# Four chunks of a Mamba, attention and FFN block in one software pipeline, with the scan's spreads by DMA and attention in fp32

**Profile.** One profiled execution on the slowest core, in us unless ns is written; L12 is line 12 of the kernel. 1 busy time (PEld: TensorE's weight loads), 2 busy tenths in 40 slices (PEclk: granted clock), 3 DMA queues, 4 the chain that ended last, 5 costly groups with the idle time before them and its releaser, 6 DMA issues. The chain is left out here.

```text
span 622.8 us, 5898 instructions
## 1 busy us (share of the span) xinstructions
PE 448.3 (72%) x1770; PEld 164.2 (26%) x1780; DVE 467.2 (75%) x506; ACT 280.6 (45%) x431; POOL 182.0 (29%) x98
## 2 busy tenths in 40 slices
PE   4876476566656878988978566756566668989886
PEld 1321111111111244333543111111111123433335
DVE  5799868898895567666178997998888747866624
ACT  4665523223313533764728643323232145466573
POOL 3034555455543100000100454555455411000010
PEclk9976978677868889999999887878876789999998
DMA  5000000000000000000010000000000000000010
GB/s 217 0 1 1 1 0 1 1 0 1 0 0 1 1 0 2 2 0 15 20 38 0 1 0 1 0 0 1 0 1 0 1 1 1 1 1 2 1 35 34
DMA packets 1763, 5.89 MB, mean 9 GB/s; under 512 B 320, under 2 KB 320, under 8 KB 1600
## 3 DMA queue, kind: packets, MB, share of 16 engines
q1 hardware_dynamic: 1728, 5.47, 2.4%
HBM read 4.42 MB, written 1.05 MB: 9 GB/s over the span
## 5 line engine op out<-in xcount | busy, mean ns | idle before, releaser
L305 POOL TENSOR_TENSOR hc_sb<-state_sb,crep_sb 128x1024 f32<-128x1024 f32 x64 | 152.5, 2384 | 136.8 <-DVE state_sb L758 111.1
L436 ACT ACTIVATE decay_sb<-ps,nega_sb 128x512 f32<-128x512 f32 x128 | 85.1, 687 | 158.0 <-DVE state_sb L758 111.3
L1081 PE MATMUL ps<-hc_sb,c_sb 128*32 128x512 f32 x256 | 81.9, 740 | 45.6 <-POOL hc_sb L305 33.8
L721 DVE TENSOR_TENSOR ps<-ps,brep_sb 128x1024 f32<-128x1024 f32 x56 | 68.9, 1230 | 26.1 <-PE ps L1011 24.9
L758 DVE TENSOR_TENSOR_SCAN state_sb<-decay_sb,state_sb,ps 128x512 f32<-128x512 f32 x64 | 78.7, 1268 | 1.1
L1011 PE MATMUL ps<-delta_sb,c_sb 128*128 128x512 f32 x64 | 44.0, 824 | 31.4 <-ACT decay_sb L436 27.8
L1011 PE MATMUL ps<-du_sb,c_sb 128*128 128x512 f32 x64 | 48.9, 906 | 23.2 <-DVE ps L721 23.2
L815 DVE TENSOR_REDUCE negmax_sb<-ps 128x1 f32<-128x128 f32 (+7 forms) x64 | 45.8, 752 | 19.4 <-PE ps L1113 19.0
L758 DVE TENSOR_TENSOR_SCAN state_sb<-decay_sb,ps 128x512 f32<-128x512 f32 x48 | 56.0, 1207 | 0.8
L494 ACT ACTIVATE brep_sb<-ps 128x512 f32<-128x512 f32 (+3 forms) x96 | 41.4, 494 | 29.8 <-PE ps L1150 26.7
L316 POOL TENSOR_TENSOR delta_sb<-delta_sb,b_sb 128x512 f32<-128x512 f32 x4 | 4.2, 1038 | 164.1 <-DVE delta_sb L887 164.1
(11 more groups left out here) (160 smaller groups left out, 719.3 us busy)
## 6 DMA issues: line engine op xcount, KB each, us to landing
x_sb<-x SPq DMA_DIRECT2D x3, 512.0 KB, 3.7
w_sb<-wts SPq DMA_DIRECT2D x1, 1365.0 KB, 8.6
out<-decay_sb SPq DMA_DIRECT2D x4, 256.0 KB, 2.2
c_sb<-cst SPq DMA_DIRECT2D x1, 593.0 KB, 5.7
decay_sb<-convw SPq DMA_DIRECT2D x1, 512.0 KB, 6.8
w_sb<-wts SPq DMA_DIRECT2D x1, 314.5 KB, 6.0
b_sb<-b SPq DMA_DIRECT2D x1, 0.5 KB, 6.1
```

Source lines behind the costliest of these rows:

```text
L305: nc.gpsimd.tensor_tensor(hc_sb[:, slot:slot + 2, :], state_sb[:, st:st + 2, :], twice(crep_sb[:, c, ng, :]), ALU.mult).then_inc(S["hc_rea ...
L436: nc.scalar.activation(decay_sb[:, i % NDEC, :], bank(s), ACT.Exp, scale=nega_sb[:, col:col + 1]).then_inc(S["decay_ready"], 1)
L721: nc.vector.tensor_tensor(drive_at(k), banks(DU_BANK, 2), twice(brep_sb[:, c, ng, :]), ALU.mult).then_inc(S["drive_ready"], 1)
L1081: mm(bank(4 + c, rows=slice(32 * j, 32 * j + 32)), C("sum"), hc_sb[:, i % NHC, :], start=(ng == 0), stop=(ng == NG - 1)).then_inc(S["hc_su ...
```

**Starting point.**

| | us |
|---|---|
| time, median of 3 runs (lowest, highest) | 625.44 (623.15, 628.15) |
| profiled execution, its time | 624.57 |
| profiled execution, its span | 622.8 |
| DVE busy | 467.2 (75%) |
| PE busy | 448.3 (72%) |
| ACT busy | 280.6 (45%) |
| POOL busy | 182.0 (29%) |
| bytes moved by all DMAs | 5.89 MB |

**Reference program.**

```python
def mamba_block(x, ...):
    xn = rmsnorm(x, norm_m_w)
    x_ssm, z = jnp.split(xn @ in_proj_w.T, 2, axis=-1)
    x_ssm = silu(causal_conv4(x_ssm) + conv_b)
    ssm_p = x_ssm @ x_proj_w.T                      # B, C (16 each) and dt_raw
    delta = softplus(dt_raw @ dt_w.T + dt_b)
    h_t = exp(delta_t * A) * h_(t-1) + delta_t * B_t * x_t     # 256 x 16 states
    y_t = sum over states of h_t * C_t, + x * D_skip
    return x + (y * silu(z)) @ out_proj_w.T

def attention_block(h, ...):                        # 4 heads of 32, 2 kv heads, causal
    q, k, v = rmsnorm(h) @ q_w.T, ...
    h = h + softmax(q k^T / sqrt(32)) v @ o_w.T
    xn = rmsnorm(h)
    return h + (silu(xn @ gate_w.T) * (xn @ up_w.T)) @ down_w.T

x = layernorm(x + attention_block(mamba_block(x)))
x = layernorm(x + gelu(x @ w1 + b1) @ w2 + b2)
```

**Change tried.** The four chunks (two per sequence) go through one loop of 106 slots. In slot P each engine does its share of scan pair P (two tiles; 16 pairs a chunk), and between these it does steps of other chunks: generators `pre` (projection), `head` (out projection, q, k, v), `attend` and `tail` (FFNs and norms) yield the slot at which each of their steps is due. The scan ends with slot 64; attention of the last two chunks and the last two FFNs reach beyond it.

Delta, du, B and C are written to DRAM and read back by DMAs that repeat each row over the partitions, so `drep_sb`, `durep_sb`, `brep_sb` and `crep_sb` all stand in SBUF. The drive is a DVE product of two SBUF tiles, written to PSUM. Softplus and du are computed by POOL (four products and sums of 128 x 1024). Attention uses fp32 q and k directly, each head on its own 32 rows of PE; only the mask and the negative row maxima (as two bf16 parts) are added by bf16 matmuls. The softmax denominators come out of the weighted sum, by columns of ones next to v. The state at a chunk's end is kept in `carry_sb`, copied by POOL. Silu and Gelu are computed by ACT from their own tables.

```diff
-def build(nc, x, wts, cst, convw, b2, out):
+def build(nc, x, wts, cst, convw, b2, out, bc_dram, delta_dram, du_dram):
...
+NEVER = 10 ** 6
+SLOTS = 106
+PRE_AT = {1: 2.5, 2: 22.5, 3: 38.5}
+HEAD_AT = {0: 18, 1: 34, 2: 50, 3: 66}
+ATT_AT = {0: 23, 1: 39, 2: 60, 3: 74}
+TAIL_AT = {0: 43.5, 1: 59.75, 2: 74, 3: 95}
...
+def advance(stages, now):
+
+    for item in stages:
+        while item[0] <= now:
+            item[0] = next(item[1], NEVER)
+
...
+def pair_at(P):
+
+    k, p = P // PAIRS, P % PAIRS
+    return k, p // NG, p % NG
...
+        DRIVE, Y, P0, P1, S0, S1, V = 0, 2, 3, 4, 5, 6, 7
+        MAX_BANK = [S0, S1, V]
...
+            def bounce_delta(k):
+                sp.wait_ge(S["delta_ready"], k + 1)
+                sp.dma_start(delta_dram[k].rearrange("(h p) t -> p h t", h=NH), delta_sb[:, :, :]).then_inc(delta_bounced, 16)
...
+            def every_group(rows, first, step):
+
+                return bass.AP(rows.tensor, rows.offset + first * CT, [[step * CT, NS], [0 if step else CT, DS], [1, CT]])
...
+            def load_delta(k, pr):
+                U = 4 * k + pr
+                sp.wait_ge(delta_bounced, 16 * (k + 1))
+                if U >= NREP:
+                    sp.wait_ge(S["decay_ready"], 8 * (U - NREP + 1))
+                for e in range(2):
+                    sp.dma_start(drep_sb[:, U % NREP, e, :],
+                                 every_group(delta_dram[k], DS * (2 * pr + e), 0)).then_inc(drep_loaded[U % NREP], 16)
...
+                yield PRE_AT.get(k, 0) + 5.25
+                pool.wait_ge(S["expabs_ready"], k + 1)
+                if k:
+                    pool.wait_ge(du_bounced, 16 * k)
+                nc.gpsimd.tensor_scalar(du_sb[:, :, :], expabs_sb, 1.0, -1.0, ALU.add, ALU.add).then_inc(S["rounded"], 1)
+                pool.wait_ge(S["rounded"], k + 1)
+                nc.gpsimd.tensor_tensor(du_sb[:, :, :], du_sb[:, :, :], expabs_sb, ALU.subtract).then_inc(S["residue_ready"], 1)
+                pool.wait_ge(S["relu_ready"], 2 * k + 2)
+                pool.wait_ge(S["log1p_ready"], k + 1)
+                nc.gpsimd.tensor_tensor(delta_sb[:, :, :], delta_sb[:, :, :], log1p_sb, ALU.add).then_inc(S["softplus_ready"], 1)
+                pool.wait_ge(S["softplus_ready"], k + 1)
+                pool.wait_ge(S["residue_ready"], k + 1)
+                nc.gpsimd.tensor_tensor(delta_sb[:, :, :], delta_sb[:, :, :], du_sb[:, :, :],
+                                        ALU.subtract).then_inc(S["delta_ready"], 1)
+                pool.wait_ge(S["delta_ready"], k + 1)
+                nc.gpsimd.tensor_tensor(du_sb[:, :, :], delta_sb[:, :, :], xs_sb[:, k % 2, :, :],
+                                        ALU.mult).then_inc(S["du_ready"], 1)
+
...
+            def hc(P):
+                k, pr, ng = pair_at(P)
+                pool.wait_ge(S["state_ready"], 2 * P + 2)
+                if pr == 0:
+                    pool.wait_ge(crep_loaded[ng], 16 * (k + 1))
+                if P >= NHC // 2:
+                    pool.wait_ge(S["hc_summed"], 2 * P - NHC + 2)
+                st, slot = 2 * P % NST, 2 * P % NHC
+                nc.gpsimd.tensor_tensor(hc_sb[:, slot:slot + 2, :], state_sb[:, st:st + 2, :],
+                                        twice(crep_sb[:, ng, :]), ALU.mult).then_inc(S["hc_ready"], 1)
+                if k % NC == 0:
+                    p = P % PAIRS
+                    nc.gpsimd.tensor_copy(carry_sb[:, 2 * p:2 * p + 2],
+                                          state_sb[:, st:st + 2, CT - 1]).then_inc(S["carry_ready"], 1)
...
+                for u in range(2 * n):
+                    yield t + 1.25 + u / 2
+                    _, _, q0 = score_unit(k, u)
+                    act.wait_ge(S["scores_ready"], before + u + 1)
+                    if before + u >= NPT:
+                        act.wait_ge(S["pv_ready"], before + u + 1 - NPT)
+                    nc.scalar.activation(pt_sb[:, (before + u) % NPT, :, q0:CT], banks(S0, 2)[:, :, q0:CT],
                                          ACT.Exp).then_inc(S["probs_ready"], 1)
...
+            def decay(i):
+                P, s = i // 2, i % 2
+                _, pr, ng = pair_at(P)
+                U = P // 4
+                if P % 4 == 0 and s == 0:
+                    act.wait_ge(drep_loaded[U % NREP], 32 * (U // NREP + 1))
+                if i >= NDEC:
+                    act.wait_ge(S["state_ready"], i - NDEC + 1)
+                col = (2 * pr + s) * NG + ng
...
+                for n in range(max_units(k)):
+                    yield t + n / 4
+                    i, h, _, K = max_unit(k, n)
+                    dve.wait_ge(S["max_scores"], before + n + 1)
+                    nc.vector.tensor_reduce(mx_sb[:, n:n + 1], bank(MAX_BANK[n % 3], 0, K), AX.X,
+                                            ALU.max).then_inc(S["max_ready"], 1)
...
+            def drive(P):
+                k, pr, ng = pair_at(P)
+                U = P // 4
+                if P % 4 == 0:
+                    dve.wait_ge(durep_loaded[U % NREP], 32 * (U // NREP + 1))
+                if pr == 0:
+                    dve.wait_ge(brep_loaded[ng], 16 * (k + 1))
+                if P:
+                    dve.wait_ge(S["state_ready"], 2 * P)
+                nc.vector.tensor_tensor(banks(DRIVE, 2), durep_sb[:, U % NREP, :, :], twice(brep_sb[:, ng, :]),
+                                        ALU.mult).then_inc(S["drive_ready"], 1)
+
+            def scan(i):
+                P, s = i // 2, i % 2
+                k, _, _ = pair_at(P)
+                dve.wait_ge(S["decay_ready"], i + 1)
+                if s == 0:
+                    dve.wait_ge(S["drive_ready"], P + 1)
+                    if i >= NST:
+                        past = P - NST // 2
+                        dve.wait_ge(S["hc_ready"], past + 1)
+                        if past // PAIRS % NC == 0:
+                            dve.wait_ge(S["carry_ready"], past // PAIRS // NC * PAIRS + past % PAIRS + 1)
+                first = 0.0
+                if k % NC:
+                    col = 2 * (P % PAIRS) + s
+                    if s == 0:
+                        dve.wait_ge(S["carry_ready"], k // NC * PAIRS + P % PAIRS + 1)
+                    first = carry_sb[:, col:col + 1]
+                nc.vector.tensor_tensor_scan(state_sb[:, i % NST, :], decay_sb[:, i % NDEC, :], bank(DRIVE + s), first,
+                                             ALU.mult, ALU.add).then_inc(S["state_ready"], 1)
+
+            def finish_y(n):
+
+                k, h = n // NH, n % NH
+                dve.wait_ge(S["hc_summed"], PAIRS * (n + 1))
+                if h == 0 and k:
...
+            for slot in range(SLOTS):
+                if slot >= 10 and slot % 8 == 2 and slot <= ALL_PAIRS + 2:
+                    finish_y(slot // 8 - 1)
+                advance(stages, slot)
+                if slot < ALL_PAIRS:
+                    drive(slot)
+                advance(stages, slot + 0.25)
+                if slot < ALL_PAIRS:
+                    scan(2 * slot)
+                advance(stages, slot + 0.5)
+                if slot < ALL_PAIRS:
+                    scan(2 * slot + 1)
+                advance(stages, slot + 0.75)
 
         @block.tensor
         def _(pe):
...
+            def attend(k):
+                t, c, before, n = ATT_AT[k], k % NC, maxes_before(k), max_units(k)
+                pe_q = qk_sb[:, k % NQK, 0, :]
+                for m in range(n):
+                    yield t if m < 3 else t + 1 + (m - 3) / 4
+                    i, h, diagonal, K = max_unit(k, m)
+                    rows = slice(32 * h, 32 * h + 32)
+                    if m == 0:
+                        pe.wait_ge(S["qk_stored"], k + 1)
+                        if k:
+                            pe.wait_ge(S["h2_ready"], k)
+                    if m >= 3:
+                        pe.wait_ge(S["max_ready"], before + m - 2)
+                    kk = (k if diagonal else k - 1) % NQK
+                    b = MAX_BANK[m % 3]
+                    last = mm(bank(b, 0, K), pe_q[rows, 128 * i:128 * i + 128], qk_sb[rows, kk, 1, 0:K], start=True,
+                              stop=not diagonal)
+                    if diagonal:
+                        last = mm(bank(b, K - 128, K), identb[:, :], maskb[:, :], start=False, stop=True)
+                    last.then_inc(S["max_scores"], 1)
+                t += n // 4 + 1
...
+                def scores_t(u):
+                    g, j, q0 = score_unit(k, u)
+                    kk = (k - c + j // 4) % NQK
+                    if u == 0:
+                        pe.wait_ge(S["maxrows_stored"], k + 1)
+                    else:
+                        pe.wait_ge(S["probs_ready"], before + u)
+                    for e in range(2):
+                        h = 2 * g + e
+                        rows = slice(32 * h, 32 * h + 32)
+                        mm(bank(S0 + e, q0, CT), qk_sb[rows, kk, 1, 128 * (j % 4):128 * (j % 4) + 128], pe_q[rows, q0:CT],
```

(212 more changed lines are left out.)

1411 lines of the change are left out of this document (406 added, 1005 removed).

**Forecast.** The prediction took DVE to bound the scans and summed 45 us ahead of them, 396 us of scan stretch and 125 us behind to 566 us, against 625 us before. It predicted 565 us, 505 to 635 us with 8 chances in 10.

**Effect.** The edit cost 20.2% of the run time.

The pipelined kernel took 754.09 us (median of 4 runs, 747.62 to 755.78), the kernel before 626.8 us beside it: a ratio of 1.2021, with a 95% interval of 1.1928 to 1.2113. It is 20% slower. The profiled execution has a span of 752.5 us, and the mean granted clock of TensorE fell from 0.871 to 0.739.

A forecast was written before the change was run, and what follows sets the result against it.

The forecast's parts named there:

- DVE as the bound of the scan stretch: Scans beside other chunks' work: DVE's work, with its waits for POOL, sets the length of the stretch, 396 us.
- PE stays near as busy: Whole kernel: fp32 attention matmuls of about 1.1 us replace bf16 ones, the spreads leave PE, and its load barely changes.
- The end: Behind the last scan: the last two chunks' attention and the last FFN run unhidden, 125 us.
- The start: Ahead of the scans: loads, projection of one chunk and the bounce through DRAM take some 45 us.
- The wait of the drive for POOL: Each of 64 drives, now reading two SBUF operands, waits about half of POOL's 2.34 us, 77 us in all.
- The way to slower that the prediction named: Drives: each waits POOL's whole 2.34 us, 150 us in all, giving 640 us; slower by over 1% had chance 0.16.
- The sum for DVE winning each time: Drives in the scans: if DVE wins against POOL every time, the kernel takes about 500 us.

**Why the prediction was wrong.**

**What made the kernel slower.** The main cause is attention in fp32, its scores on 32 rows of PE. With q, k, v and the probabilities in bf16, and nothing else changed, the kernel took 672.2 us in place of 754.1: 82 us, against the 127 us that the change lost to the kernel before (626.8). Much of it is the clock: with the score matmuls on all 128 rows (the sum over heads in place of one head), still in fp32 and with as many columns, it took 723.4 us, the granted clock of the last chunk's scores went from 0.50 to 1.00, and an untouched pair of weighted sums from 1.98 to 1.08 us. (The clock's price is likely above these 31 us, since the two score matmuls of a pair no longer ran side by side: at full clock two side by side took 1.13 us, in series 1.98.) A 32-row matmul is not slow by itself: right behind 128-row matmuls of the FFN it ran at full clock, 1.12 us. Second comes the port that DVE and POOL share, 24 us (730.4 us with one of the drive's operands in PSUM and B left out), and third the transfers that spread delta, du, B and C, 15 us (739.4 us with an eighth of the columns). All three away gave 609.9 us, 2.6% below the kernel before, so together they account for more than the whole loss. This does not show what the overlap alone is worth: the kernel before multiplies bf16 parts of q and k in two matmuls for each transposed score tile, and a kernel with plain bf16 attention and without the pipeline was not run.

**DVE as the bound of the scan stretch: this failed.** The prediction took the 31.88 of 35 us for which DVE was busy in the old scans, added up DVE's work for the new ones, and made the sum, 396 us, the length of the stretch. It lasted 453 us, in which DVE was busy for 320 and idle for 133. No one engine paced it: the stretch fell to 425 us with bf16 attention, to 439 with small loads, to 438 without the shared port, and to 362 with all three. Here the share of an engine in a stage that stood alone did not carry over to a stage in which another engine's work was put between the same waits in a fixed order.

**"PE stays near as busy": this is the step that failed worst.** It set the fp32 attention matmuls at 1.1 us, two records of 0.6 us, read from FFN matmuls of 128 rows at a clock of 1.00, and gave PE no time of its own beside DVE in the scan stretch. PE's busy time rose from 448 to 546 us. At full clock the 1.1 us was right (1.12 measured); the clock was not. In the last chunk a pair of 32-row score matmuls took 2.08 us and a pair of weighted sums 1.98, at a clock of 0.50. That they would run at half the clock, with PE fully busy, was not in the sum. No row of the kernel before shows a 32-row fp32 matmul, but its page had 128-row fp32 records well above 0.6 us, the selecting matmuls of the scans, where the clock was 0.77 and 0.79: 0.82 us on average for delta and, in this row, 0.91 for du:

```profile
L1011 PE MATMUL ps<-du_sb,c_sb 128*128 128x512 f32 x64 | 48.9, 906 | 23.2 <-DVE ps L721 23.2
```

**The end: right that it stays bare, nearly twice as long as forecast.** 125 us were forecast and 232 measured. It has the largest share of the miss, 107 of 187 us. The forecast was 20 us of scores, 27 of maxima, 46 of scores and weighted sums and 32 of one FFN with its norms. The trace has four parts: the rest of chunk 1's FFN with the scores of chunk 2 and the out projection, q, k and v of chunk 3, the FFN of chunk 2 with the maxima of chunk 3, the scores and weighted sums of chunk 3, and its FFN (us; busy PE, PEld, DVE, ACT, POOL; clock; DMA share; GB/s):

```profile
520.20:577.80 57.60, 49.94 (x208) 19.54 (x207) 9.96 (x28) 20.47 (x31) 4.65 (x3) 0.83 0.01 5
577.80:641.80 64.00, 59.54 (x152) 22.55 (x152) 23.79 (x51) 14.03 (x19) 3.52 (x3) 0.71 0.00 1
641.80:709.50 67.70, 61.19 (x192) 16.81 (x192) 1.37 (x6) 18.02 (x23) 0.00 (x0) 0.50 0.01 4
709.50:752.50 43.00, 27.50 (x76) 11.82 (x76) 7.43 (x20) 14.03 (x19) 3.53 (x3) 0.78 0.02 6
```

So a term was left out as well as mis-sized: the FFN matmuls and norms of chunks 1 and 2 that stand behind the last scan kept PE busy for about 43 us (their matmul records added up), and the sum had only the last chunk's FFN. With all rows in use the end took 206 us, with bf16 attention 181. Even then it is longer than the 123 us in which the kernel before did attention and FFN of two chunks. The clock stood at 0.70 in place of 0.97, and the transposed scores wait for the exponential of the step before; how much of it is the order of the steps was not tried.

**The start: 45 us forecast, 66.9 measured.** The bounce through DRAM was in the forecast, but too short. DVE idled 32.6 us for the first load of du. POOL needed five operations, 33.2 to 46.4 us, for softplus and du, and then du went out to DRAM and back:

```profile
44.10 2.34 POOL L346 TENSOR_TENSOR du_sb<-delta_sb,xs_sb 128x1024 f32<-128x1024 f32 x1
...
48.09 0.47 SPq L245 DMA_DIRECT2D du_dram<-du_sb  x1
...
57.32 1.08 SPq L278 DMA_DIRECT2D durep_sb<-du_dram  x2
...
65.56 1.23 DVE L644 TENSOR_TENSOR ps<-durep_sb,brep_sb 128x1024 f32<-128x1024 f32 x1 [32.64 <-DMA durep_sb<-du_dram]
```

From the end of the product to the first drive 19 us passed.

**The wait of the drive for POOL: right in kind, too large in size.** Half of POOL's 2.34 us in each of 64 drives, 77 us, was forecast. The drives took 120.1 us in place of 78.4 (with one operand in PSUM), 42 us more, and 24 us came off the time when the wait was taken away. In some pairs DVE came first and POOL waited; how often the loads or PE kept the two apart was not counted. The way to slower that the prediction named, every drive losing to POOL at 640 us, is not what happened. (The sum for DVE winning each time, 566 less 77, is 489 us and not about 500; it does not bear on the miss.)

By stages the miss is: 22 us at the start, 57 in the scans and 107 at the end, in sum 186.5 us (before rounding) on top of the forecast 566, against a measured span of 752.5.

**What to carry to other kernels.**

Before two stages are laid side by side, add up each engine's work for the joint stage at the durations of the new instructions, and do not take it that all of it hides behind the busiest engine; then list every piece of work that stays bare at both ends, and cost it by itself. A matmul on 32 rows is not cheap by being small: alone it took 1.12 us at full clock, as much as one on 128 rows (1.09 to 1.13 in the FFN), and 2.07 us in the stretches where the clock stood at 0.50. The spreading loads and the products with two SBUF operands beside POOL were worth 2 and 3% here. Taken away one by one, they and the fp32 attention gave 121 us, all together 144.

**What the runs showed of the hardware that was not expected.**

- A stretch filled with 32-row fp32 matmuls and 64-column weighted sums (650 to 680 us) ran at a granted clock of 0.50 with PE busy for 28.8 of 30 us. The same work with 128-row score matmuls ran at 1.00. Between 128-row matmuls, 32-row fp32 ones ran at 1.00 too (630 to 640 us).
- The spreading loads ran at a flat 98 GB/s with a DMA share of 0.24 to 0.26, 2.56 us for 256 KB, while the first loads of the kernel before reached 217 GB/s. Their source pattern has 4 as its outermost dimension. The Trainium skill, DMA: Bandwidth & Descriptors, section "Rules for kernel authors", says that an outermost dimension of fewer than 16 confines a DMA to at most as many engines; a share of a quarter agrees with four of sixteen. Another shape of the pattern was not tried. A window of the kernel after in which this held throughout (last three columns: clock, DMA share, GB/s):

```profile
150.00:200.00 50.00, 24.18 (x44) 4.29 (x44) 44.98 (x33) 14.04 (x20) 27.30 (x14) 0.57 0.26 98
```

- Very small DVE operations waited for POOL too. Two of 128 x 16 elements, 203 and 230 ns as a rule, took 2.3 and 2.4 us beside POOL's products, one right after the other, and PE idled 7.4 us until the second was done, over 4 us of it these two waits. The two lines in the kernel after (shortest, median, longest ns):

```profile
L586 DVE TENSOR_SCALAR maxpart_sb<-mx_sb x4: 203/203/2332, 243.1 to 642.1; 128x16 bf16<-128x16 f32 x4
```

```profile
L589 DVE SCALAR_TENSOR_TENSOR maxpart_sb<-mx_sb,maxpart_sb x4: 228/230/2408, 245.5 to 642.4; 128x16 bf16<-128x16 f32 x4
```
